# Two transformer blocks on one core: weights of the next phase in their own buffers, fetched and split inside the running phase; shift added by VectorE

**Trace summary.** How to read it: one execution, slowest core, us unless ns; L and a number is a source line. 1 busy time by engine, 2 the same in 40 slices (tenths; PEclk the granted TensorE clock), 3 DMA queues, 4 the chain that set the end, 5 groups by cost and what they waited for, 6 DMA issues and landing times. The chain is left out here.

```text
span 2338.1 us, 69198 instructions
## 1 busy us (share of the span) xinstructions
PE 2207.9 (94%) x23879; PEld 1978.6 (85%) x23879; DVE 1510.3 (65%) x3435; ACT 1322.9 (57%) x3112; POOL 940.3 (40%) x1973
## 2 busy tenths in 40 slices
PE   8699999999969999999977999999998799999998
PEld 5589999999958988888866999999997599999997
DVE  6268888888854666666654666666666455555554
ACT  1388888888843333333326888888885533333331
POOL 3157777777732433444331333333332223323222
PEclk9799999999979999999988999999999799999999
DMA  7000000000021010000000000000000311111110
GB/s 263 22 16 20 19 17 19 19 19 19 19 84 33 23 24 13 22 23 23 21 24 26 21 17 19 19 19 19 18 18 20 93 42 44 43 43 39 37 43 31
DMA packets 66266, 79.28 MB, mean 34 GB/s; under 512 B 7578, under 2 KB 62950, under 8 KB 66172
## 3 DMA queue, kind: packets, MB, share of 16 engines
q1 hardware_dynamic: 65596, 77.45, 11.5%
q10 hardware_dynamic: 576, 0.59, 0.1%
HBM read 63.86 MB, written 14.16 MB: 33 GB/s over the span
## 5 line engine op out<-in xcount | busy, mean ns | idle before, releaser
L1222 DVE CAST mg_h_hi<-mg_hid 128x512 fp32r<-128x512 f32 x288 | 143.3, 498 | 385.2 <-ACT mg_hid L1262 384.4
L1288 PE MATMUL mg_yp<-mlp_w_hi,mg_h_hi 128*128 128x288 f32 x1152 | 340.3, 295 | 0.0
L1289 PE MATMUL mg_yp<-mlp_w_lo,mg_h_hi 128*128 128x288 f32 x1152 | 340.1, 295 | 0.0
L1290 PE MATMUL mg_yp<-mlp_w_hi,mg_h_lo 128*128 128x288 f32 x1152 | 339.6, 295 | 0.0
L1169 POOL TENSOR_TENSOR mg_x_lo<-mg_xs,mg_x_hi 128x256 fp32r<-128x256 f32 x128 | 94.5, 738 | 516.4 <-ACT mg_x_rest L1249 516.4
L1262 ACT ACTIVATE mg_hid<-mg_hp 128x512 f32<-128x512 f32 x288 | 164.3, 589 | 230.2 <-PE mg_hp L1279 229.7
L1248 ACT ACTIVATE mg_x_hi<-mg_xs 128x256 fp32r<-128x256 f32 x128 | 53.5, 418 | 416.1 <-DVE mg_xs L1203 415.6
L1224 DVE TENSOR_TENSOR mg_h_lo<-mg_hid,mg_h_hi 128x512 fp32r<-128x512 f32 x288 | 232.6, 808 | 9.9
L1277 PE MATMUL mg_hp<-mg_x_hi,mlp_w_hi 128*128 128x512 f32 x576 | 229.8, 399 | 0.0
L1279 PE MATMUL mg_hp<-mg_x_hi,mlp_w_lo 128*128 128x512 f32 x576 | 228.8, 397 | 0.0
L1278 PE MATMUL mg_hp<-mg_x_lo,mlp_w_hi 128*128 128x512 f32 x576 | 228.5, 397 | 0.0
(11 more groups left out here) (175 smaller groups left out, 5854.4 us busy)
## 6 DMA issues: line engine op xcount, KB each, us to landing
at_gate<-gate SPq DMA_DIRECT2D x256, 72.0 KB, 2.6
mg_gate<-gate SPq DMA_DIRECT2D x64, 288.0 KB, 4.3
x<-in_x SPq DMA_DIRECT2D x8, 1152.0 KB, 13.4
out_x<-x SPq DMA_DIRECT2D x16, 576.0 KB, 3.1
att_wqkv_rest<-qkv_rows SPq DMA_DIRECT2D x256, 6.8 KB
mod_wm<-in_mod_w SPq DMA_DIRECT2D x4, 864.0 KB
mw_raw<-in_fc_w SPq DMA_DIRECT2D x6, 432.0 KB, 7.7
mw_raw<-in_fc_w SPq DMA_DIRECT2D x4, 576.0 KB, 5.2
```

Source lines behind the costliest of these rows:

```text
L1288: pe.matmul(dst, h_hi[:, r, cols], w2_hi[:, m, :], start=(m == 0), stop=False)
L1289: pe.matmul(dst, h_hi[:, r, cols], w2_lo[:, m, :], start=False, stop=False)
L1290: last = pe.matmul(dst, h_lo[:, r, cols], w2_hi[:, m, :], start=False, stop=(m == MT - 1))
```

**Timings so far.**

| what | value |
|---|---|
| time, median of 3 runs (lowest to highest) | 2341.72 us (2340.71 to 2344.79) |
| profiled execution's own time, its span | 2339.88 us, 2338.1 us |
| mean granted TensorE clock | 0.967 of full speed |
| busy, whole span: PE, DVE, ACT, POOL | 2207.9, 1510.3, 1322.9, 940.3 us |
| 100 to 660 us, first attention: PE, DVE, ACT, POOL busy; clock | 551.75, 463.41, 473.41, 381.54 us; 0.98 |
| 660 to 740 us: PE busy; clock | 57.71 us; 0.79 |
| 740 to 1220 us, first feed-forward part: PE, DVE, ACT, POOL busy | 457.19, 308.22, 153.07, 184.06 us |
| 1220 to 1300 us: PE busy; clock | 63.40 us; 0.86 |
| 1300 to 1800 us, second attention: PE, DVE, ACT, POOL busy | 496.22, 327.37, 398.83, 157.84 us |
| 1800 to 1860 us: PE busy; clock | 38.40 us; 0.69 |
| 1860 to 2338 us, second feed-forward part: PE, DVE, ACT, POOL busy | 467.99, 259.18, 161.76, 137.52 us |
| L1224, VectorE subtraction of 128x512 elements | 288 times, mean 808 ns |

**Reference program.**

```python
mod = swish(c) @ w_mod + b_mod
sh_msa, sc_msa, g_msa, sh_mlp, sc_mlp, g_mlp = split(mod, 6)
xn = layernorm(x) * (1 + sc_msa) + sh_msa
q, k, v = split_heads(xn @ w_qkv + b_qkv)      # 16 heads of 18
q, k = _ln(q, g_q), _ln(k, g_k)                # first block only
o = softmax(q @ k.T * 18 ** -0.5) @ v
x = x + g_msa * (o @ w_proj + b_proj)
xn2 = layernorm(x) * (1 + sc_mlp) + sh_mlp
x = x + g_mlp * (gelu(xn2 @ w1 + b1) @ w2 + b2)   # w1: 288 x 1152
```

**Change tried.** Weights of each kind of phase get buffers that live through the kernel. The raw weights land in the place of a part that is written later (raw w1 where its low part will be, and so on), so no staging buffers are needed. The loads of the feed-forward weights are issued in iterations 2 to 6 of each attention, and their splits run in iterations 7 to 12 on ScalarE and VectorE; the weights of the second attention are loaded and split in the last group of the first feed-forward part. The weight stages of all but the first phase are gone, and so are their products of shift and weights, the DRAM rows and the fetches of them; the first attention keeps them. In the other three phases VectorE adds the shift as it multiplies by the scale: six instructions of 64 tokens per tile in place of one. The first 16 iterations of attention are unrolled in place of 8. The preparation of a feed-forward group's tiles moves from steps 1, 3, 5, 7 to 0, 2, 4, 6 and the statistics from 2, 4, 6, 8 to 1, 3, 5, 7. The factor 18 ** -0.5 of the second attention moves from the weights to the scale of the exponential. The buffers `o` and the feed-forward gate become single, semaphores are cleared once per layer, and the duplicated columns of the last 32 channels (`wm_rest`, GpSimd copies in the first stage) are gone.

```diff
+    def split(self, name, shape):
+        at = -(-self.nc.sbuf_base // 32) * 32
+        made = self.sb(name, shape, F32R)
+        return made, self.nc.alloc_sbuf_tensor_at(self.prefix + name + "_raw", shape, F32, offset=at)
...
+def modulate(dve, dst, src, scale, shift, t):
+    for c in range(3):
+        n = P if c < 2 else REST
+        for b in range(SEQS):
+            cols, seq = slice(b * L, (b + 1) * L), ds(SEQS * t + b, 1)
+            last = dve.tensor_scalar(dst[0:n, c, cols], src[0:n, c * P + b * L:c * P + (b + 1) * L],
+                                     scale[0:n, c, seq], shift[0:n, c, seq], ALU.mult, ALU.add)
+    return last
...
+def mlp_tensors(k):
+    made = {"rest": k.sb("w1_rest", [P, FF], F32R)}
+    made["hi"], made["rest_raw"] = k.split("w1_hi", [P, 2, FF])
+    made["lo"], made["raw"] = k.split("w1_lo", [P, 2, FF])
+    made["hi2"] = k.sb("w2_hi", [P, MT, C], F32R)
+    made["lo2"], made["raw2"] = k.split("w2_lo", [P, MT, C])
+    return made
...
 attention_tiles:
-        FIRST, LAST, EXTRA = 8, T - TURN, 8
+        FIRST, LAST, EXTRA = 16, T - TURN, 8
+        LOADS, SPLITS = 2, 7
...
 sync:
+                    if i == LOADS:
+                        sp.dma_start(raw_rest, w1[2 * P:C, :]).then_inc(rest_in, 16)
+                        sp.dma_start(raw_bias, w[f"fc1_b{l}"].broadcast_to([2, FF])).then_inc(rest_in, 16)
+                    if i in (LOADS, LOADS + 1):
+                        c = i - LOADS
+                        sp.dma_start(mw["raw"][:, c, :], w1[c * P:(c + 1) * P, :]).then_inc(w1_in[c], 16)
+                    if i in (LOADS + 2, LOADS + 3, LOADS + 4):
+                        c = i - LOADS - 2
+                        sp.dma_start(mw["raw2"][:, PARTS[c], :], w2[:, PARTS[c], :]).then_inc(w2_in[c], 16)
...
-                    if within(t, T):
+                    if normed and within(t, T):
...
 vector:
+                    if not normed:
+                        modulate(dve, xs, tp[:, XT_BANK, :], scale, shift, t).then_inc(s["xs"], 1)
+                        return
...
+                    if i in (SPLITS + 2, SPLITS + 3):
+                        c = i - SPLITS - 2
+                        dve.wait_ge(w1_hi_done, c + 1)
+                        dve.tensor_tensor(mw["lo"][:, c, :], mw["raw"][:, c, :], mw["hi"][:, c, :], ALU.subtract)
+                    if i in (SPLITS + 3, SPLITS + 4, SPLITS + 5):
+                        c = i - SPLITS - 3
+                        dve.wait_ge(w2_hi_done, c + 1)
+                        dve.tensor_tensor(mw["lo2"][:, PARTS[c], :], mw["raw2"][:, PARTS[c], :], mw["hi2"][:, PARTS[c], :], ALU.subtract)
...
 scalar:
+                    if i in (SPLITS + 1, SPLITS + 2):
+                        c = i - SPLITS - 1
+                        act.wait_ge(w1_in[c], 16)
+                        act.wait_ge(rest_lo, 1)
+                        act.activation(mw["hi"][:, c, :], mw["raw"][:, c, :], ACT.Copy).then_inc(w1_hi_done, 1)
+                    if i in (SPLITS + 2, SPLITS + 3, SPLITS + 4):
+                        c = i - SPLITS - 2
+                        act.wait_ge(w2_in[c], 16)
+                        act.activation(mw["hi2"][:, PARTS[c], :], mw["raw2"][:, PARTS[c], :], ACT.Copy).then_inc(w2_hi_done, 1)
...
 mlp_groups:
-        PREP = (1, 3, 5, 7)
-        STAT = (2, 4, 6, 8)
+        PREP = (0, 2, 4, 6)
+        STAT = (1, 3, 5, 7)
...
-                    b = scale[:, :, ds(SEQS * n, SEQS)].unsqueeze(3).broadcast_to([P, 3, SEQS, L])
-                    dve.tensor_tensor(xs[j % 2][:, :, :].rearrange("p c (b q) -> p c b q", b=SEQS),
-                                      tp[:, 0:3 * P].rearrange("p (c b q) -> p c b q", c=3, b=SEQS), b, ALU.mult).then_inc(s["xs"], 1)
+                    modulate(dve, xs[j % 2], tp, scale, shift, n).then_inc(s["xs"], 1)
...
-                        pe.wait_ge(rows_in[1 - u], parity_count(g, 1 - u, 32))
...
 program:
         for l in range(2):
-            attention(nc, w, res, dram, l)
-            mlp(nc, w, res, dram, out, l)
+            with ExitStack() as layer:
+                sems = Kit(nc, layer, f"layer{l}_")
+                rows_out = sems.sem("rows_out")
+                if l == 0:
+                    prologue(nc, w, res, dram, aw, sems.sems, rows_out)
+                    mw = mlp_tensors(k)
+                attention_tiles(nc, w, res, dram, l, aw, mw, sems.sems, rows_out)
+                mlp_groups(nc, w, res, dram, out, l, aw, mw, sems.sems)
```

More of the change, by code:

```diff
@@ L132, in three, with channels_up @@
     return last
[L135 to L139, removed]
+def channels_up(pe, out, tile, ident):
+    for c in range(2):
+        pe.transpose(out[:, c * P:(c + 1) * P], tile[:, c * P:(c + 1) * P], ident[:, :])
+    return pe.transpose(out[0:REST, 2 * P:3 * P], tile[:, 2 * P:C], ident[:, :])
 def normalise(act, xn, res, t):
[L144 to L147, removed]
+    return act.activation(xn[:, :].unsqueeze(1), res["x"][:, ds(t, 1), :], ACT.Identity, bias=res["nb"][:, ds(t, 1)], scale=res["rs"][:, ds(t, 1)])
+def modulate(dve, dst, src, scale, shift, t):
[6 more added lines that the diff above has]
+    return last
 def statistics(dve, res, s, bn, mv, idle, column, t):
@@ L283, in _ @@
         dve.tensor_tensor(silu[:, :], cond[:, :], rec[:, :], ALU.mult).then_inc(silu_done, 1)
-        for l in range(2):
-            for part in (SHIFT_MSA, SHIFT_MLP):
-                dve.memset(res[f"adapt{l}{part}"][REST:REST + 1, 2, :], 1.0)
+        dve.memset(res[f"adapt0{SHIFT_MSA}"][REST:REST + 1, 2, :], 1.0)
         for n in range(PIECES):
@@ L303, in _ @@
         pool.memset(res["mhalf"][:, :], -0.5).then_inc(rs_done, 1)
[L304 to L311, removed]
         for n in range(PIECES):
@@ L325, in attention @@
-def attention(nc, w, res, dram, l):
-    with ExitStack() as ctx:
[L327 to L340, removed]
@@ L343, in attention_weights, with attention_tensors @@
-def attention_weights(w, res, dram, k, block, l, wqkv_hi, wqkv_lo, wqkv_rest, wo_hi, wo_lo, wo_rest, gains, rows, modulated):
+    return {"feat_read": (feat_read, 2), "hot": (oh_in, 16), "gates": (gate_out, 64)}
+def attention_tensors(k):
+    made = {"rest": [k.sb(f"wqkv_rest{u}", [P, 2 * QKVH], F32R) for u in range(2)], "o_rest": k.sb("wo_rest", [P, C], F32R), "gains": k.sb("gains", [P, 1])}
+    made["hi"], made["rest_raw"] = k.split("wqkv_hi", [P, 2, 2 * QKVH])
+    made["lo"], made["raw"] = k.split("wqkv_lo", [P, 2, 2 * QKVH])
+    made["o_hi"], made["o_rest_raw"] = k.split("wo_hi", [P, 2, C])
+    made["o_lo"], made["o_raw"] = k.split("wo_lo", [P, 2, C])
+    return made
@@ new lines, in mlp_tensors, with prologue @@
+def mlp_tensors(k):
[4 more added lines that the diff above has]
+    made["lo2"], made["raw2"] = k.split("w2_lo", [P, MT, C])
+    return made
+def prologue(nc, w, res, dram, aw, sems, rows_out):
+    with ExitStack() as ctx:
+        k = Kit(nc, ctx, "first_", sems)
+        rows = k.sb("rows_hi", [P, 2, QKVH], F32R), k.sb("rows_lo", [P, 2, QKVH], F32R), rows_out
+        first = dict(res)
+        first[f"adapt0{SHIFT_MSA}"] = k.sb(f"adapt0{SHIFT_MSA}", [P, 3, P])
+        with nc.Block() as block:
+            modulated = modulation(w, first, dram, k.renamed("mod_"), block)
+            attention_weights(w, first, dram, k, block, aw, rows, modulated)
@@ L347, in attention_weights, with low_bias @@
+def low_bias(dve, dst, raw, pick):
+    return dve.scalar_tensor_tensor(dst, dst, pick, raw, ALU.mult, ALU.add)
+def attention_weights(w, res, dram, k, block, aw, rows, modulated):
+    wqkv_hi, wqkv_lo, wqkv_rest, wo_hi, wo_lo, wo_rest, gains = (aw[n] for n in ("hi", "lo", "rest", "o_hi", "o_lo", "o_rest", "gains"))
     raw = k.sb("raw", [P, 3, 2 * QKVH])
     oraw = k.sb("oraw", [P, 3, C])
-    obias, obias_hi = k.sb("obias", [P, C]), k.sb("obias_hi", [P, C], F32R)
+    obias = k.sb("obias", [P, C])
@@ L357, in attention_weights @@
     hi_done, ohi_done, rows_done, rhi_done, rlo_done = (k.sem(n) for n in ("hi", "ohi", "rows", "rhi", "rlo"))
-    shift = res[f"adapt{l}{SHIFT_MSA}"]
+    shift = res[f"adapt0{SHIFT_MSA}"]
     ORDER = (2, 0, 1)
@@ L382, in _ @@
         sp.dma_start(obias[BIAS:BIAS + 2, :], bo.broadcast_to([2, C])).then_inc(o_in, 16)
[L383 to L388, removed]
+        sp.wait_ge(g_zero, 1)
+        for s in range(2):
+            for r in range(4):
+                sp.dma_start(gq[32 * r:32 * r + HD, s:s + 1], w[f"gain{s}"].rearrange("o d -> d o")).then_inc(g_in, 16)
         for n, (done, rows) in enumerate(((rhi_done, rows_hi), (rlo_done, rows_lo))):
             sp.wait_ge(done, 2)
-            sp.dma_start(dram[f"qkv_rows{l}"][n], rows[:, :, :].rearrange("p a b -> p (a b)").bitcast(F32)).then_inc(rows_out, 16)
-        if modulated:
-            sp.wait_ge(*modulated["gates"])
+            sp.dma_start(dram[f"qkv_rows0"][n], rows[:, :, :].rearrange("p a b -> p (a b)").bitcast(F32)).then_inc(rows_out, 16)
+        sp.wait_ge(*modulated["gates"])
     @block.vector
@@ L402, in _ @@
```

(102 more changed lines are left out.)

267 lines of the change are left out of this document (119 added, 148 removed).

**After the run.** The edit cost 2.0% of the run time.

The kernel after the change takes 2392.16 us (median of 4 runs, 2378.17 to 2397.69), against 2341.22 us of the kernel before beside it (4 runs, 2340.56 to 2344.79). The ratio is 1.0205, with a 95% interval of 1.0157 to 1.0253: slower by about 48 us by the ratio, 51 us by the two medians. The profiled execution took 2396.18 us, with a span of 2394.4 us.

What follows compares the result with a forecast made beforehand. TensorE was taken to set the pace inside the four phases, with nothing hidden between them. 2341.7 - 37.5 (joints) - 10 (earlier preparation) + 7 (splits) = 2301 us, range 2278 to 2324.

Steps and rivals of the forecast that it cites:

- The step that failed: Inside the phases: TensorE sets the pace, so work joining other engines moves the end only if TensorE waits.
- the joints: Between phases, last matmul to next first matmul: nothing hides; 11 us saved at each feed-forward one, 15.5 at the middle, together 37.5.
- The move of the steps: Feed-forward groups: preparation one step earlier ends TensorE's 8.4 us wait for the last tile's low part; about 10 us saved.
- The price of the six instructions: VectorE's preparation: six instructions at 173 ns replace a 557 ns multiply, about 0.5 us more per tile, 2 us per joint.
- The strongest way to the other side: Three phases: VectorE's extra 0.5 us on every tile's chain, 192 tiles, costs 96 us, about 2397 us; no chance of its own.
- A chance of 0.05: Whole kernel: the chance given to the change making it slower.
- The weight splits: Early attention iterations: about 9 us on each of VectorE and ScalarE, half may show, costing 4 us and 3 us.

Runs made afterwards that it cites:

- the one with both put back: Kernel after the change with the one multiply in place of the six instructions (shift left out) and the old step order: 2336.66 us, ratio 1.0003 to the kernel before.

**Why the prediction was wrong.**

The main cause of the loss is that VectorE's six small multiply-adds per tile, which add the shift, stand where one multiply stood. With the one multiply put back in their place (the shift left out) the kernel took 2292.5 us, 0.980 of the kernel before, where the change as it is took 1.020 of it: the six cost 95 us. In the feed-forward parts, which became 69 us shorter by that in the profiled execution, it is not VectorE's own time that is lost, but a loop of waits: ScalarE waits for the prepared tile with its next GELU behind it, and VectorE then waits for that GELU. With the six instructions kept, and only ScalarE's copies of the prepared tile moved behind its next GELU, the two parts became 70.1 us shorter, as short as with the one multiply, and the kernel took 2320.4 us, 0.994 of before. In the second attention, 23.6 us longer than with the one multiply, nothing of the kind was tried. There the trace has TensorE waiting for VectorE once in each steady iteration, about 0.2 us each time, and with the one multiply it does not.

Point by point:

- *The step that failed.* The prediction charged the six instructions only at the joints, 2 us at each, and put them at nothing inside the phases, since TensorE is busy nearly all of the time there. For the feed-forward parts it even forecast a gain of about 10 us, as preparation moves a step earlier and TensorE's 8.4 us of waiting for the last tile would go. Instead these parts became 30.9 and 18.2 us longer, and the second attention 36.7 us. By the run with the one multiply, the six instructions cost 46.1 and 22.5 us in the feed-forward parts, 23.6 us in the second attention and 9.6 us at the joints, in the profiled executions. The reading took VectorE's idle time (busy 308 of 480 us) for room. But much of it was spent in turns with ScalarE: before the change, too, ScalarE waited 2.8 to 4.9 us for each prepared tile of the first part, and VectorE up to 2.1 us for a GELU.
- *The move of the steps* was a gain, as forecast, and a larger one. With the one multiply the two feed-forward parts took 483.2 and 483.4 us, 19.5 us less than before the change. In the change as it is, undoing the move gave 2487.9 us, 1.061 of before, so it is worth 94 us there. Of these, 48 us are its worth with the one multiply; the other 46 us are what it hides of the six instructions, which cost 142 us in the old order.
- *The joints.* Forecast was a gain of 37.5 us from the three weight stages that leave the path: 11 us at each feed-forward joint, 15.5 us at the attention's. Measured were 11.7, 12.3 and 14.6 us, together 38.6 us. The mechanism was right. That the size fits is in part luck: the tail and the start of the first feed-forward joint took 7.1 us where 10 were estimated, and the preparation 13.2 us where 10.5 were.
- *The price of the six instructions.* They were priced at 173 ns each, from a row with 8 elements, so 0.5 us more per tile. A row of 64 elements from PSUM shows 322 to 346 ns, and six in a row take 1.59 us, 1.04 us more than the one multiply. The price was half of what it is.
- *The strongest way to the other side.* The prediction named the right rival: 0.5 us on the chain of all 192 tiles, 96 us, and 2397 us. The 95 us and 2392 us measured are so close by two errors that cancel. The extra per tile is 1.04 us, which would be 200 us over 192 tiles, and not half of it is paid. Against the run with the one multiply, a group of four tiles in the middle of the feed-forward parts is 3.4 and 1.6 us longer, so 0.9 and 0.4 us per tile, and an iteration of the second attention 0.3 us. A chance of 0.05 was too low for a chain that the prediction itself read as already just late.
- *The weight splits* were the second term mis-sized. Forecast were 7 us in all, half of the work of about 9 us on each engine. The work was as estimated (8.6 us on ScalarE and 9.2 us on VectorE in each attention), but measured were 13.9 us in the first attention and 16.2 us in the second. With the splits one iteration later, so that ScalarE does not wait for VectorE's read of the buffer that it overwrites, these were 8.1 and 10.2 us. So 11.8 us of the 30 come from that wait, 6.4 and 5.7 us long, which the shared place of raw rows and high part makes. The other 18 us are about all of the work, where half was expected.
- *The second attention's first five iterations* took 5.6 us more in the profiled execution after the change. The cause stays open. Of the five profiled kernels with the six instructions, three show such a loss (5.6, 4.1 and 1.0 us) and two do not (0.3 and 0.0 us); the two with the one multiply do not.

Without the six instructions, and so without the shift, the time met the forecast: 0.980 of before is 47 us less, where 41 us were forecast, with more from the joints (48.1 us in the profiled execution) and from the step order, and less from the attentions, where the splits cost 26.8 us and not 7.

The sum, from the two profiled executions: -4.0 (start) -38.6 (joints) +13.0 +30.9 +36.7 +18.2 (phases) +0.1 = +56.3 us, against spans of 2338.1 and 2394.4 us.

**What to carry to other kernels.**

Idle time of a helper engine is room only if the engine is not idle because another one waits for it in turn: look at what its idle time ends with, whether the releaser itself had just waited for this engine, and what urgent work stands behind the wait. The wait alone does no harm: with the one multiply ScalarE still waited 2.0 to 5.9 us for each tile, and TensorE did not. When work is added to such a loop, move the consumer's instruction behind the consumer's other urgent work first; one step later for ScalarE's copies was worth 70 us here, more than the 39 us of all three joints. Price a small instruction by a row of the same source memory and size, and add up a run of them from start to end; and when a buffer is used twice to save space, see which engine's order decides when it is free.

**What the runs showed of the hardware.**

- Six instructions of 64 elements with scale and shift from SBUF and input from PSUM start 0.25 us apart, though each row is 0.33 us long, and those on 32 partitions (323 ns) are nearly as long as those on 128 (335 ns).
- The start of the kernel differs between executions, and the granted clock does not show all of it. These are the last 72 matmuls that work out shift, scale and gate, after the change and with ScalarE's copies later, two kernels that do not differ there (duration in ns, shortest, median and longest; first and last start in us):

```profile
L276 PE MATMUL mod_feat<-mod_condT,mod_wm x72: 417/421/581, 46.1 to 66.9; 128*128 128x128 f32 x32, 33*128 33x128 f32 x16, 128*32 128x128 f32 x16, 33*32 33x128 f32 x8
L276 PE MATMUL mod_feat<-mod_condT,mod_wm x72: 269/275/377, 43.9 to 55.7; 128*128 128x128 f32 x32, 33*128 33x128 f32 x16, 128*32 128x128 f32 x16, 33*32 33x128 f32 x8
```

  The granted clock was 1.00 of full speed over both, and yet they took 20.8 and 11.8 us. The first qkv matmul then came at 86.2 and 74.8 us, and the first attention was 597.8 and 590.8 us long, so 18 us of the difference between these two executions lie there. In the stretch from 80 to 130 us the granted clock was 0.66 and 0.86. The profiled execution with the one multiply has the quick start too, at 74.6 us; the one with both put back, which has the same edits at the start, has the slow one, at 86.2 us. Why the matmuls go at two paces stays open. The runs of the one kernel after the change spread over 20 us, where those before spread over 4. That is why the phases are compared by their lengths.
